# Attention: one VectorE product for the new columns of four units, ahead of the next unit's masking

## The edit

`normalise` no longer scales the new columns of each unit. After every fourth unit's reciprocal, `normalise_new` waits for that reciprocal and scales the new columns of all four units in one VectorE product, 128 x 4 x 32, with the four reciprocals broadcast along the 32 columns. It stands between `invert` and `mask_and_max`, that is in front of the masking of the next unit. It raises a semaphore of its own, for which TensorE waits before it turns the group's new columns.

```diff
+        new_normed = sem("a_new_normed")
...
+            def normalise_new(tile, unit):
+                if unit % OG != OG - 1:
+                    return
+
+                dve.wait_ge(inverted, unit_count(tile, unit) + 1)
+                nc.vector.tensor_tensor(new_probs[:, unit // OG % 2], probs[:, 0:OG, CACHE:KEYS],
+                                        inverse[:, 0:OG].unsqueeze(2).broadcast_to([P, OG, SEQ]), ALU.mult).then_inc(new_normed, 1)
+
             def normalise(tile, unit):
                 n, s = unit_count(tile, unit), unit % SLOTS
                 dve.wait_ge(inverted, n + 1)
-                nc.vector.tensor_scalar(new_probs[:, unit // OG % 2, unit % OG, :], probs[:, s, CACHE:KEYS], inverse[:, s:s + 1], None, ALU.mult)
                 nc.vector.tensor_scalar(probs[:, s, 0:CACHE], probs[:, s, 0:CACHE], inverse[:, s:s + 1], None, ALU.mult).then_inc(normed, 1)
...
-            pipeline(dve, TILES, UNITS, [(await_scores, HK), (invert, HK + 1), (mask_and_max, HK), (normalise, HK + 1), (scale_weights, 0), (low_weights, 0)])
+            pipeline(dve, TILES, UNITS, [(await_scores, HK), (invert, HK + 1), (normalise_new, HK + 1), (mask_and_max, HK), (normalise, HK + 1), (scale_weights, 0), (low_weights, 0)])
...
                 if unit % OG == OG - 1:
+                    pe.wait_ge(new_normed, group_count(tile, unit) + 1)
                     wait(pe, new_kept, group_count(tile, unit))
```

## The program it belongs to

```python
scores = jnp.einsum('bqhd,bkhd->bhqk', q, k_all) * SCALE      # keys: 512 cached, then 32 new
scores = jnp.where(valid[:, None, None, :], scores, -1e+30)
probs = jax.nn.softmax(scores, axis=-1)
o = jnp.einsum('bhqk,bkhd->bqhd', probs, v_all)
```

## Baseline

| | before |
|---|---|
| time, median of 3 | 2228.57 us (2228.35 to 2229.31) |
| profiled execution: its own time, and span | 2226.78 us, 2224.9 us |
| TensorE matmuls (PE) | 2113.5 us busy, 95% |
| VectorE (DVE) | 1268.8 us busy, 57% |
| ScalarE (ACT) | 1150.0 us busy, 52% |
| granted TensorE clock, 900 to 1900 us | 1.00 |
| attention's score matmuls, first to last start | 726.4 to 2001.9 us |

### Its profile

The page is one execution under the profiler, slowest core; times in us unless marked ns, Lnnn a source line. Parts: engine busy times, 40 slices in busy tenths (PEclk is TensorE's granted clock), DMA queues, the critical chain, the costliest instruction groups (busy, mean ns, idle before and its releaser), DMA issues. The chain is left out here.

```text
span 2224.9 us, 49174 instructions
## 1 busy us (share of the span) xinstructions
PE 2113.5 (95%) x14736; PEld 1845.3 (83%) x14736; DVE 1268.8 (57%) x3956; ACT 1150.0 (52%) x2754; POOL 685.0 (31%) x801
## 2 busy tenths in 40 slices
PE   5999998999994899999999999999999999998997
PEld 4888887888883789889888988988989988896776
DVE  5666665666662655555555555555555555554886
ACT  3333334333332566656656556656665665663443
POOL 0666664666665022211222122221222212210000
PEclk7999999999997899999999999999999999999998
DMA  5233334233335888888888888888888878850111
GB/s 182 81 113 113 113 104 156 81 113 113 113 104 178 291 273 264 254 261 276 254 264 273 255 265 273 261 254 274 263 255 262 274 255 265 274 176 25 47 44 40
DMA packets 310587, 430.34 MB, mean 193 GB/s; under 512 B 30786, under 2 KB 229314, under 8 KB 310531
## 3 DMA queue, kind: packets, MB, share of 16 engines
q1 hardware_dynamic: 273522, 295.41, 42.9%
q0 software_dynamic: 36864, 134.23, 17.8%
q10 hardware_dynamic: 144, 0.01, 0.0%
HBM read 374.87 MB, written 54.67 MB: 193 GB/s over the span
## 5 line engine op out<-in xcount | busy, mean ns | idle before, releaser
L1021 PE MATMUL scores<-k_seq,q_seq 128*128 128x288 f32 (+1 forms) x2048 | 563.0, 398 | 34.8 <-DMA k_seq<-in_k_turned 31.8
L1050 PE MATMUL outs<-probs_t,v_seq 128*128 128x128 f32 x4096 | 543.6, 276 | 0.0
L965 ACT ACTIVATE probs_t<-cached_t 128x512 f32<-128x512 f32 x512 | 305.6, 597 | 410.9 <-PE cached_t L1031 410.7
L1050 PEld LDWEIGHTS outs<-probs_t,v_seq 128*128 128x128 f32 x4096 | 497.4, 192 | 1.3
L1021 PEld LDWEIGHTS scores<-k_seq,q_seq 128*128 128x128 f32 x2048 | 352.1, 192 | 96.7 <-DMA k_seq<-in_k_turned 32.1
L923 DVE RECIPROCAL inverse<-total 128x1 f32<-128x1 f32 x512 | 83.7, 164 | 575.7 <-PE scores L1021 575.2
L957 ACT ACTIVATE probs<-scored,top 128x544 f32<-128x544 f32 x512 | 380.3, 743 | 31.1 <-DVE top L917 30.6
L917 DVE CUSTOM_DVE_ANT_0 scored<-scores,mask_rows 128x544 f32<-128x544 f32 x512 | 360.9, 705 | 23.2 <-PE scores L1021 23.2
L1031 PE MATMUL cached_t<-ident,probs 128*128 128x128 f32 x2048 | 308.6, 273 | 0.0
L1031 PEld LDWEIGHTS cached_t<-ident,probs 128*128 128x128 f32 x2048 | 255.2, 141 | 52.9 <-issue 2.8
L889 POOL COPY rows_now<-value_rows 128x4 uint32 (+1 forms) x64 | 12.0, 187 | 924.4 <-PE outs L1050 495.3
(11 more groups left out here) (178 smaller groups left out, 2351.3 us busy)
## 6 DMA issues: line engine op xcount, KB each, us to landing
k_seq<-in_k_turned SPq DMA_DIRECT2D x1024, 128.0 KB, 2.5
q_kept<-q_out SPq DMA_DIRECT2D x32, 1024.0 KB, 4.3
q_seq<-q_kept SPq DMA_DIRECT2D x64, 512.0 KB, 3.5
mask_rows<-mask_rows_kept SPq DMA_DIRECT2D x64, 272.0 KB, 3.8
w_rows<-in_Wq SPq DMA_DIRECT2D x32, 256.0 KB, 4.2
x_rows<-in_x SPq DMA_DIRECT2D x32, 256.0 KB, 2.9
wo_rows<-in_Wo SPq DMA_DIRECT2D x32, 256.0 KB, 3.1
k_kept<-k_out SPq DMA_DIRECT2D x32, 256.0 KB, 4.7
```

Source lines behind the costliest of these rows:

```text
L965: nc.scalar.activation(probs_t[:, unit % 2, 0:CH, :], cached_t[:, :, :], ACT.Copy).then_inc(cached_kept, 1)
L1021: ins = nc.tensor.matmul(scores[:, low:high].rearrange("p (j t) -> p j t", t=PSIZE), q_seq[:, par, h, :], k_seq[:, par, first:last, h, :], ...
L1050: ins = nc.tensor.matmul(outs[:, i, quad * P:(quad + 1) * P], v_seq[:, par, c, h * D:(h + 1) * D], probs_t[:, unit % 2, c, :], start=(c == ...
```

## On the chip

The kernel now needs 0.94% more time.

| | before | with the change |
|---|---|---|
| time, median of 4 | 2228.94 us (2228.35 to 2229.53) | 2249.97 us (2249.1 to 2250.9) |
| ratio to before | | 1.0094, 95% interval 1.0077 to 1.0112 |
| span of the profiled execution | 2224.9 us | 2247.6 us |
| VectorE busy | 1268.8 us | 1235.2 us |
| TensorE matmuls busy | 2113.5 us | 2138.4 us |

The kernel became 21.0 us slower, and 20.7 us more lie between the first and the last score matmul. VectorE had 33.6 us less to do and the kernel gained nothing from it. The granted TensorE clock was 1.00 from 760 to 1980 us in both.

A forecast was written before the change was run, and what follows sets the result against it. TensorE was taken to bound the kernel, with the single score buffer's loop deciding the loss: 0.31 us delay less 0.17 us spare leaves 0.14 us, times 128 groups 18 us; 2228.6 + 18 = 2247 us, range 2239 to 2257 us.

The forecast's parts named there:

- TensorE bounds the kernel here, and lighter work for VectorE shortens nothing: Attention's steady part: TensorE matmuls run without recorded idle; VectorE, 57% busy, loses three small scalings in four units, gaining nothing.
- The loop has about 0.17 us to spare: Single score buffer: next weight load 0.24 us after masking's end, 0.07 us where held up, so 0.17 us spare.
- The masking starts 0.31 us later, 0.14 us of it reach TensorE, 18 us in all, 2247 us: Every fourth unit: masking 0.39 us after the reciprocal instead of 0.08; beyond 0.17 spare, 0.14 us in 128 groups.
- Nothing for the late exponential: The masked unit's exponential comes 0.31 us later, but its sum is needed only after the late next scores: no cost.
- More spare time than read: Rival: TensorE's queue loads weights ahead, matmul start 0.1 us later is the limit; about 2229 us; chance within 0.2% 0.09.

## Looking back

### Why the prediction was right, with one term too small

**The main cause.** In every fourth step the product stands between a unit's scores and their masking, and TensorE may not write the next scores before the masking is done, as there is one score buffer. In 128 of 512 steps the masking started 0.33 us later, 0.21 us for the product and 0.12 us for its wait for the reciprocal just ahead; about 0.17 us of that was spare, and 0.16 us held TensorE up: 128 x 0.16 = 20.5 us of the 21.0 us measured. With the same product behind the masking the kernel took 2228.72 us beside 2229.30 us for the kernel before, with a ratio of 0.9997 (0.9988 to 1.0007): nothing is left of the loss. By the same arithmetic the product's 0.21 us alone would have cost 128 x (0.21 - 0.17) = 5 us, and the wait's 0.12 us alone would have stayed within the spare time; this is an estimate that no run has tested.

**"TensorE bounds the kernel here, and lighter work for VectorE shortens nothing": right.** VectorE's busy time fell by 33.6 us, and even where the grouped product did no harm, behind the masking, the time stayed the same. The Trainium skill, Perfetto Trace Analysis, section Optimizing Scalar/DVE Operations, says that grouping into larger operations can improve throughput "if the engine is saturated". This trace fits it: VectorE was 57% busy, so not saturated, and grouping gained nothing.

**"The loop has about 0.17 us to spare": right.** The loop is that of the one score buffer: scores, masking, the next scores. The spare time was read as the distance from the masking's end to the next score's weight load, 0.24 us, less the 0.07 us that it has where the load really waits for the masking. Four kernels with different delays put it to the test. The delay is read between the reciprocal's and the masking's start, less the 0.08 us of before; the loss is the time above the kernel before (2228.94 us for the change, 2229.30 us for the others, each timed beside it), divided by 128 groups:

| in front of every fourth masking | masking later by | time above before | loss for each group | taken by the spare time |
|---|---|---|---|---|
| product of three units, old reciprocals | 0.16 us | 0.6 us | 0.00 us | 0.16 us |
| scaling of one column, fresh reciprocal | 0.25 us | 11.0 us | 0.09 us | 0.16 us |
| the change | 0.33 us | 21.0 us | 0.16 us | 0.17 us |
| the product twice | 0.53 us | 48.0 us | 0.38 us | 0.15 us |

The first row lies within its measurement's uncertainty of no loss. From the others the spare time comes out as 0.15 to 0.17 us whatever the delay, so it is a threshold and not a share.

**"The masking starts 0.31 us later, 0.14 us of it reach TensorE, 18 us in all, 2247 us": right in kind, 3 us too small.** The prediction took 0.18 us from a reciprocal to the instruction that waits for it; here it was 0.20 us. The product's 0.21 us until the next start was read rightly, from a product of the same size in the second layer. The missing 0.02 us in 128 groups are 2.6 us, nearly all of the 3 us. The masking behind the product also lasted 0.72 us instead of 0.70 us, which the prediction had not counted, but the weight load then followed after 0.06 us instead of 0.07 us, so that little of it is left. The loss is what the spare time leaves of the delay, so that an error of 0.02 us in 0.33 us is one of an eighth in the 0.16 us that are lost.

**"Nothing for the late exponential": right.** With the product done twice the masking was 0.53 us late, and the exponential's sum still came at 1218.54 us, 0.40 us before the reciprocal that uses it, which the scores released.

**More spare time than read: this rival did not come true.** The prediction's strongest way to the other side was that the start of the score matmul, 0.1 us behind that of its weight load, is the real limit. Where the load is held up, the matmul starts with it, but the turning behind the scores comes 1.02 us after that start (1217.10 to 1218.12) instead of 0.91 us (1207.48 to 1208.39). What is gained at the matmul's start is lost again behind it, so the weight load was the right place to measure from.

### What to carry to other kernels

Before an instruction is put in front of another on an engine with much idle time, look for what the second one releases: its spare time is the distance from its end to what follows, less the same distance where that really is held up. Count the full distance from the producer to the new instruction and from it to the next start; only what exceeds the spare time counts, and that counts once for each time the loop is run. Independent work of an idle engine belongs behind the instruction that the bounding engine waits for, even when this calls for one more wait elsewhere.

### What the hardware showed that I had not expected

**The loss hardly shows as idle time.** The lines of the list of waits for TensorE's score weight loads (total us, times, longest), first of the kernel before, then of the kernel after, for the whole span:

```profile
PEld scores L1021 <- DVE top L917: 6.0, 6, 1.7
```

```profile
PEld scores L1029 <- DVE top L918: 9.1, 23, 1.7
```

Only 3.1 us and 17 more waits are recorded, where 128 steps lost 20.5 us. The rest is inside busy time, whose ends are modelled: the four score matmuls of a held-up step last 1.18 us instead of 1.08 us, and the busy time of all matmuls rose by 24.9 us to 2138.4 us with the same 14736 instructions, still 95% of the span. The group of the score matmuls has 12.3 us of it, the kernel after here, against 563.0 us and 398 ns before:

```profile
L1029 PE MATMUL scores<-k_seq,q_seq 128*128 128x288 f32 (+1 forms) x2048 | 575.3, 404 | 34.5 <-DMA k_seq<-in_k_turned 31.3
```

**A wait for the instruction just ahead has a price on the same engine.** Behind a reciprocal of 0.16 us, an instruction that does not need it started 0.08 us after the reciprocal's start, and one that waits for its result 0.20 us after it: 0.12 us more. The Trainium skill, VectorE: DVE Perf Modes, section The DRAIN you can't avoid, says of chained copies that "the semaphore costs nothing extra here". No run here chains copies; behind a reciprocal of one column the wait did cost something, these 0.12 us.

**A very small instruction is hardly cheaper for what stands behind it.** The scaling of one column by a reciprocal took 0.215 us on average and let the masking start after 0.13 us; the product of 128 x 96 elements took 0.24 us and let it start after 0.16 us, and that of 128 x 128 elements 0.29 us and 0.21 us. In the kernel with two products in a row this last distance was 0.21 us for both, with the wait ahead of the first alone, so it does not depend on the wait.

**The spare time is not the same in every step.** In the kernel before, in a step in which TensorE also turns a group's new columns ahead of the value product:

```profile
1201.82 0.70 DVE L917 CUSTOM_DVE_ANT_0 scored<-scores,mask_rows 128x544 f32<-128x544 f32 x1
...
1201.97 0.27 PE L1037 MATMUL new_t<-ident,new_probs 128*128 128x128 f32 x1
...
1202.87 0.79 PEld L1021 LDWEIGHTS scores<-k_seq,q_seq 128*128 128x128 f32 x4
```

The weight load comes 0.35 us after the masking's end at 1202.52, not 0.24 us. The change's product always fell into a step with the shorter distance. In the longer one 0.35 - 0.07 = 0.28 us are spare, and the same delay of 0.33 us would cost 128 x 0.05 = 6 us, as an estimate; no run has tested it.
